# Macaron block on one core: two sorted blocks per feed-forward instead of three, the first feed-forward's last block finished inside the projection

## The edit

Each feed-forward now has two sorted blocks, described by a `Plan`. In the first feed-forward, 6 tiles are dense, in 32 units of one expert and 384 tokens (two chunks of 3 tiles, the experts outside), all in the head; the blocks have 14 and 12 tiles, which makes 71 and 63 slot tiles, 36 and 32 pairs. In the second, 8 tiles are dense in units of 512 tokens, 23 in the head and 9 in the tail, and the blocks have 14 and 10 tiles: 71 and 55 slot tiles, 36 and 28 pairs. All fronts run in the head, two steps a unit. Rows to be scattered are normalized a second time into a ring of 8 tiles. x is loaded before the later weights, and both scatter buffers are cleared after them. The rows of the first feed-forward's second block (`Late`) are gathered and combined within the projection: two tiles before its weights are cut, then two a chunk; the statistics of its first five chunks are taken during the last sorted pairs.

The diff, cut to its core:

```diff
 WGROUPS = E // WGROUP
 STAGES = 2
 BT = 8
-BLOCKS = TILES // BT
-SLOT_TILES = BT * TOP_K + E - 1
-PAIRS = (SLOT_TILES + 1) // 2
-ROWS = 2 * PAIRS * P
-N = (BLOCKS - 1) * PAIRS
+MAX_TILES = 16
 GU = 2 * INTER
 XS_RING, Y_RING, G_RING = 5, 3, 4
-OFFSETS = 17
-HEAD, TAIL = 21, 11
-ROOT_AT = {1: 7, 2: 6}
-MOMENTS_AT = 45
-FIRST, SECOND, THIRD = 2, 13, 14
-COMBINE = {1: (47, 50, 54, 57), 2: (61, 64, 68, 71), 3: (3, 6, 8, 11)}
+XN_RING, SCATTER_RING = 4, 8
+EARLY_CHUNKS = 5
+LATE_RING = 4
...
+class Front:
+
+
+    def __init__(self, first, n):
+        self.first, self.n = first, n
+        self.turns = (n + 1) // 2
+        self.slots = n * TOP_K + E - 1
+        self.pairs = (self.slots + 1) // 2
+        self.steps = self.turns + 9
+
...
+class Plan:
+
+
+
+    def __init__(self, chunks, units, head, blocks, cuts_in_head, done=None):
+        self.chunks, self.units, self.head = chunks, units, head
+        self.tail = len(units) - head
+        self.blocks = [Front(*b) for b in blocks]
+        first = chunks[0][0]
+        self.dense = Front(first, sum(n for _, n in chunks))
+        self.fronts = [self.dense] + self.blocks
+        self.before = [sum(f.n for f in self.fronts[:i]) for i in range(len(self.fronts) + 1)]
+        self.cuts_in_head = cuts_in_head
+        self.stores_before = done.pairs if done else 0
+        self.scatters_before = sum(front.n for front in done.blocks) if done else 0
+        self.gathers_before = done.blocks[0].n if done else 0
+        self.slots = [(b, p) for b, front in enumerate(self.blocks) for p in range(front.pairs)]
+        self.pairs = len(self.slots)
+        self.head_fronts = {}
+        unit = 1
+        for f, front in enumerate(self.fronts[1:], 1):
+            for r in range(0, front.steps, 2):
+                self.head_fronts[unit] = [(f, x) for x in (r, r + 1) if x < front.steps]
+                unit += 1
+        assert unit <= head
+
+    def tiles_of(self, n):
+
+        b, p = self.slots[n]
+        return 1 if 2 * p + 1 == self.blocks[b].slots else 2
+
+    def pair_base(self, b):
+        return sum(front.pairs for front in self.blocks[:b])
...
+class Late:
+
+
+    def __init__(self, nc, ctx, plan, y_stored, ys_dram):
+        front = plan.blocks[-1]
+        self.plan, self.y_stored, self.ys_dram = plan, y_stored, ys_dram
+        self.first, self.n, self.rows = front.first, front.n, front.slots * P
+        assert self.n % 2 == 0
+        self.index = ctx.enter_context(nc.sbuf_tensor("late_index", [P, self.n, TOP_K], U32))
+        self.weight = ctx.enter_context(nc.sbuf_tensor("late_weight", [P, self.n, TOP_K], F32))
+        self.row_gathered = [ctx.enter_context(nc.semaphore(f"late_gathered{i}")) for i in range(LATE_RING)]
+        self.combined = ctx.enter_context(nc.semaphore("late_combined"))
+
+    def pool_gather(self, pool, gathered, j):
+
+        if j == 0:
+            for r in range(Y_RING):
+                pool.wait_ge(self.y_stored[r], 16 * len([n for n in range(self.plan.pairs) if n % Y_RING == r]))
+        if j >= LATE_RING:
+            pool.wait_ge(self.combined, TOP_K * ((j - LATE_RING) // 2 * 2 + 2))
+        for k in range(TOP_K):
+            pool.indirect_dma_start(gathered[j // 2 % 2][:, j % 2, k, :], None, self.ys_dram,
+                                    bass.IndirectOffsetOnAxis(self.index[:, j, k:k + 1], 0),
+                                    bounds_check=self.rows - 1, oob_is_err=False
+                                    ).then_inc(self.row_gathered[j % LATE_RING], 16)
+
+    def vector_combine(self, dve, gathered, x_res, pair):
+
+        for k in range(TOP_K):
+            for j in (2 * pair, 2 * pair + 1):
+                if k == 0:
+                    dve.wait_ge(self.row_gathered[j % LATE_RING], 16 * TOP_K * (j // LATE_RING + 1))
+                else:
+                    dve.wait_ge(self.combined, TOP_K * 2 * pair + 2 * k - 1 + j % 2)
+                x = x_res[:, self.first + j, :]
+                dve.scalar_tensor_tensor(x, gathered[pair % 2][:, j % 2, k, :], self.weight[:, j, k:k + 1],
+                                         x, ALU.mult, ALU.add).then_inc(self.combined, 1)
...
+        def combine_steps():
+
+            steps, n = {}, plan.pair_base(1) + 4
+            for pair in range(blocks[0].n // 2):
+                at = n + 7 * pair // 2
+                for half in range(2):
+                    steps.setdefault(at + half, []).append((0, 2 * pair, half))
+            return steps
+
+        def tail_combine_steps():
+
+            steps = {}
+            if late is None:
+                for pair in range(blocks[1].n // 2):
+                    for half in range(2):
+                        steps.setdefault(3 + 9 * pair // 4 + half, []).append((1, 2 * pair, half))
+            return steps
+
+        slot_combines, tail_combines = combine_steps(), tail_combine_steps()
+        first_index = 1 + (blocks[0].turns + 6) // 2
+        out_at = {}
+        for m in range(len(scatter_tiles)):
+            behind = m - SCATTER_RING + 1
+            at = first_index + (m // 2 if behind <= 0 else max(4, behind * 9 // (2 * max(n for _, n in chunks)) + 2))
+            if at < HEAD:
+                out_at.setdefault(("unit", at), []).append(m)
+            else:
+                out_at.setdefault(("slot", 0), []).append(m)
+        late_tiles = out_at.pop(("slot", 0), [])
+        for j, m in enumerate(late_tiles):
+            out_at.setdefault(("slot", -1 + 5 * j // 3), []).append(m)
...
+            def scatter(m):
+                b, i = scatter_tiles[m]
+                if i == 0:
+                    pool.wait_ge(index_ready, b + 1)
+                    if x_in is not None:
+                        pool.wait_ge(xs_zeroed[b], 16 * -(-(xs_dram[b].shape[0] // P) // (2 * Y_RING)))
+                pool.wait_ge(xn_out_ready, m + 1)
+                for k in range(TOP_K):
+                    pool.indirect_dma_start(xs_dram[b], bass.IndirectOffsetOnAxis(index[b][:, i, k:k + 1], 0),
+                                            xn_out[:, m % SCATTER_RING, :], None, bounds_check=blocks[b].slots * P - 1,
+                                            oob_is_err=False).then_inc(scattered[m % SCATTER_RING], 16)
 
...
+            def normalize_out(m):
+
+                b, i = scatter_tiles[m]
+                if m >= SCATTER_RING:
+                    act.wait_ge(scattered[m % SCATTER_RING], scatters_of(m % SCATTER_RING, m))
+                act.activation(xn_out[:, m % SCATTER_RING, :], x_res[:, blocks[b].first + i, :], ACT.Identity,
+                               bias=nmr[:, b + 1, i:i + 1], scale=rstd[:, b + 1, i:i + 1]).then_inc(xn_out_ready, 1)
...
+                for m in out_at.get(("unit", k), []):
+                    normalize_out(m)
...
                                    ALU.subtract).then_inc(w_lo_ready, 1)
 
+            late.pool_gather(pool, late_gathered, 0)
+            late.pool_gather(pool, late_gathered, 1)
             cut_weights(0)
-            norm.ready.pool_root(pool, 1)
             cut_weights(1)
...
+            for c in range(CHUNKS):
                 for i in range(4):
+                    if i in (0, 2):
+                        j = 2 * c + i // 2 + 2
+                        if j < late.n:
+                            late.pool_gather(pool, late_gathered, j)
                     third(c, i)
-            for c in (CHUNKS - 2, CHUNKS - 1):
-                for i in range(4):
-                    third(c, i)
...
+            late_pairs = {1: (0,), 2: (1,), 3: (2,), 4: (3,), 5: (4, 5)}
+            for c in range(CHUNKS):
+                par = (c + 1) % 2
                 rest_of(c, 0)
-                if norms:
-                    stats(c + 2)
+                for pair in late_pairs.get(c, ()):
+                    late.vector_combine(dve, late_gathered, x_res, pair)
                 rest_of(c, 1)
-                if split:
+                if c + 1 < CHUNKS:
                     norm.vector_lo(dve, c + 1, par)
+                if EARLY_CHUNKS <= c + 2 < CHUNKS:
+                    g = c + 3 - EARLY_CHUNKS
+                    dve.wait_ge(late.combined, TOP_K * 2 * sum(len(late_pairs[k]) for k in range(1, c + 1)))
+                    steps.then(norm.ready.vector_stats(dve, x_res, (c + 2) * CHUNK_TILES, CHUNK_TILES))
+                    norm.ready.vector_variance(dve, steps, g)
...
+        plan1 = Plan(chunks=[(0, 3), (3, 3)], units=[(c, e) for e in range(E) for c in range(2)], head=2 * E,
+                     blocks=[(6, 14), (20, 12)], cuts_in_head=2)
+        plan2 = Plan(chunks=[(0, 4), (4, 4)], units=[(c, e) for c in range(2) for e in range(E)], head=23,
+                     blocks=[(8, 14), (22, 10)], cuts_in_head=1, done=plan1)
```

(154 more changed lines are left out.)

785 lines of the change are left out of this document (378 added, 407 removed).

## What the kernel has to compute

```python
# x: (4, 1024, 256) fp32 = 4096 tokens = 32 tiles of 128
x = x + 0.5 * ffn(layernorm(x))
x = x + attention(layernorm(x))        # 16 heads of 16, causal
x = x + 0.5 * ffn(layernorm(x))

def ffn(x):                             # 16 experts, top 4, hidden 256, inter 128
    probs = softmax(x @ gate_w.T)
    topk_w, topk_idx = top_k(probs, 4); topk_w /= sum(topk_w)
    scores = scatter of topk_w over the 16 experts     # zero elsewhere
    act = silu(x @ w1[e]) * (x @ w3[e])
    return sum over e of scores[:, e] * (act @ w2[e])
```

## Baseline

| | before |
|---|---|
| median of 3 runs | 1553.34 us (1551.98 to 1553.5) |
| span of the profiled execution | 1547.0 us |
| mean granted TensorE clock | 0.959 |
| PE busy | 1405.2 us (91%), 9668 matmuls |
| DVE busy | 1038.6 us (67%) |
| ACT busy | 776.2 us (50%) |
| POOL busy | 640.8 us (41%), 192 scatters, 192 gathers |
| DMA | 198.95 MB, mean 129 GB/s |

### Its profile

The page is one execution under the profiler, slowest core; times in us unless marked ns, Lnnn a source line. Parts: engine busy times, 40 slices in busy tenths (PEclk is TensorE's granted clock), DMA queues, the critical chain, the costliest instruction groups (busy, mean ns, idle before and its releaser), DMA issues. The chain is left out here.

```text
span 1547.0 us, 30284 instructions
## 1 busy us (share of the span) xinstructions
PE 1405.2 (91%) x9668; PEld 952.0 (62%) x9668; DVE 1038.6 (67%) x2828; ACT 776.2 (50%) x1317; POOL 640.8 (41%) x679
## 2 busy tenths in 40 slices
PE   4899999999978768999999999999698999999997
PEld 3777888988856622333333333333377888898886
DVE  5765636366788668888888788786167564444667
ACT  4413566555135523676566566567461245655530
POOL 3371342777644460223222232223235407077665
PEclk9999999999989967999999999999789999999999
DMA  7741566888326920353334343300131227588873
GB/s 255 246 190 59 178 201 192 263 256 247 105 59 172 226 89 1 47 72 50 43 43 65 41 63 43 42 3 2 46 105 62 95 77 247 156 259 253 252 232 109
DMA packets 159212, 198.95 MB, mean 129 GB/s; under 512 B 18180, under 2 KB 132440, under 8 KB 159064
## 3 DMA queue, kind: packets, MB, share of 16 engines
q1 hardware_dynamic: 140632, 146.67, 36.4%
q0 software_dynamic: 18432, 50.36, 10.3%
HBM read 105.21 MB, written 91.49 MB: 127 GB/s over the span
## 5 line engine op out<-in xcount | busy, mean ns | idle before, releaser
L1626 ACT ACTIVATE attn_prob<-attn_b_ps 128x1024 f32<-128x1024 f32 (+3 forms) x352 | 304.1, 870 | 204.6 <-PE attn_b_ps L1832 203.4
L505 POOL DMA_INDIRECT xs_dram<-ffn_xn,ffn_index x192 | 190.2, 990 | 253.1 <-DVE ffn_index L780 196.8
L1812 PE MATMUL attn_a_ps<-k_rows,q_rows 96*128 96x512 bf16 (+3 forms) x768 | 246.5, 349 | 23.9 <-DVEq L1664 7.3
L1677 DVE CUSTOM_DVE_ANT_0 attn_scored<-attn_a_ps,mask_wide 128x384 bf16<-128x384 f32 (+2 forms) x384 | 202.7, 556 | 43.3 <-PE attn_a_ps L1812 37.6
L519 POOL DMA_INDIRECT ffn_gathered<-ys_dram,ffn_index x192 | 195.4, 1018 | 82.5 <-issue 56.0
L1566 POOL TENSOR_SCALAR_AFFINE_SELECT attn_prob<-attn_prob 128x512 f32<-128x512 f32 x128 | 81.2, 636 | 348.6 <-ACT attn_prob L1626 346.3
L824 DVE TENSOR_TENSOR ffn_xs_lo<-ffn_xt_ps,ffn_xs_hi 128x512 fp32r<-128x512 f32 x144 | 97.7, 679 | 154.8 <-ACT ffn_xs_hi L596 154.2
L1682 DVE TENSOR_REDUCE attn_max_a<-attn_a_ps 128x1 f32<-128x512 f32 (+1 forms) x272 | 180.8, 688 | 28.8 <-PE attn_a_ps L1812 24.5
L1832 PE MATMUL attn_b_ps<-q_rows,k_rows 98*128 98x512 bf16 (+3 forms) x768 | 187.8, 333 | 0.3 <-ACT attn_prob L1626 0.3
L1856 PE MATMUL attn_o_ps<-attn_prob,attn_v_now 128*17 128x256 f32 (+1 forms) x2560 | 188.0, 367 | 0.0
L1812 PEld LDWEIGHTS attn_a_ps<-k_rows,q_rows 96*128 96x128 bf16 x768 | 69.5, 98 | 190.1 <-DVE attn_max_a L1682 70.2
(11 more groups left out here) (209 smaller groups left out, 2619.7 us busy)
## 6 DMA issues: line engine op xcount, KB each, us to landing
ffn_xs<-xs_dram SPq DMA_DIRECT2D x138, 256.0 KB, 3.5
ys_dram<-ffn_y SPq DMA_DIRECT2D x138, 256.0 KB, 2.8
xs_dram<-ffn_y SPq DMA_DIRECT2D x16, 768.0 KB, 10.9
qk_parts<-proj_cut SPq DMA_DIRECT2D x32, 384.0 KB, 3.1
k_rows<-qk_parts SPq DMA_DIRECT2D x96, 128.0 KB, 4.9
q_rows<-qk_parts SPq DMA_DIRECT2D x96, 128.0 KB, 7.4
ffn_w_stage<-in_L_ffn_w_dram SPq DMA_DIRECT2D x64, 128.0 KB, 2.4
x_res<-in_L_attn_x_dram SPq DMA_DIRECT2D x4, 1024.0 KB, 8.3
```

The source lines that it names most:

```text
L505: pool.indirect_dma_start(xs_dram[(b + 1) % 2], bass.IndirectOffsetOnAxis(index[:, b, i, k:k + 1], 0), xn[:, b % 2, i, :], None, bounds_ch ...
L1626: act.activation(prob[PROB[kt]][:, h:h + heads, prob_at(kt, kt * P):prob_at(kt, S)], b_ps[:, slot, :].rearrange("p (h t) -> p h t", h=head ...
L1677: ins = dve.tensor_tensor_reduce(out=scored[:, bank, part], in0=a_ps[:, bank, part], in1=mask_wide[:, HALF - keys:HALF], scale=1.0, scalar ...
L1812: ins = pe.matmul(a_ps[:, bank, i * keys:end], q_rows[q][0:SROWS, h0 + i, qt * P:(qt + 1) * P], k_rows[q][0:SROWS, h0 + i, first:first + k ...
```

## Forecast, written ahead of the run

TensorE was taken to bound both feed-forwards. The projection starting 42 us earlier, less 20 us charged there, plus 17 us saved in the second feed-forward, gave 39 us saved: 1515 us, range 1494 to 1536.

## On the chip

New time over old: 1.022, so slower.

The changed kernel takes 1584.53 us (median of 4 runs, 1582.87 to 1587.43) against 1552.66 before: 1.022 times as long, 95% interval 1.0197 to 1.0243. It is 32 us slower.

What follows compares the result with a forecast made beforehand.

Steps and rivals of the forecast that it cites:

- The sorted stages get shorter by fewer slot tiles: Both feed-forwards: 68 pairs at 3.2 us from near 184 to near 400 us; second, 64 pairs for 72 save 29 us.
- The projection costs 20 us more than before: Projection: first five chunks at least 13 us each against 11 to 12, two tiles gathered before weight cuts 8 us; 20 charged.
- The chunk's sum: Projection, GpSimd: 48 gathers of 1.02 us beside 32 subtractions of 1.3 us make the first five chunks at least 13 us each.
- The first head grows by 27 us: First feed-forward: units 106 us, the other 64 us grow to about 78; sorted pairs begin near 184 us instead of 157.1.
- The second head grows by 17 us: Second feed-forward: 23 head units and 24 routed tiles cost 17 us more than 21 and 16.
- The last tail saves 4 to 6 us: Second feed-forward's end: 40 gathers at 1.02 us and the last combination, about 52 us with the store, against 58.
- Nothing moves between the projection and the second feed-forward: Between projection and second feed-forward: the forecast's sum has no term for this stretch.
- The slower way that was named: Near 1560 us if routing chains and scatter ring stall TensorE 40 us more in both heads and projection surcharge doubles; slower 0.07.

## Review

### Why the prediction was wrong

The forecast was 1515 us, 39 us faster; measured were 1584.5, 32 us slower.

The main cause of the measured outcome is the issue of the last block's gathers by GpSimd in a place that hides less than half of them. Before, 32 gathers of the first feed-forward's last block started between 392.1 and 436.0 us, while TensorE worked on 11 dense units (busy for all of 400 to 430 us). The change does away with these units and puts 48 gathers into the projection, ahead of and between the subtractions by which GpSimd makes the third bf16 part of q and k, and which the projection waits for. With the gathers and the 48 additions of their rows left out of the projection the kernel took 1548.5 us instead of 1584.5: 36 us for that work, where the whole loss is 32. With the additions alone left out it took 1582.8 (one run), so the gathers are nearly all of the price. With the same gathers and additions ahead of the projection, and nothing beside them, it took 1610.9. The second cause is packing: two routing steps of a 14-tile front per dense unit in VectorE's order leave TensorE idle. With the same steps spread over more units the kernel took 1569.6, and with both edits 1534.6, which is below the 1553.8 of the kernel before in the same runs.

Point by point:

- **The sorted stages get shorter by fewer slot tiles.** Right in kind, and a little too small. The first was forecast at about 216 us and took 210.9, after 229.5. The second was to save 29 us and saved 30.8, from 230.0 to 199.2; that forecast doesn't follow from its own rate, as eight pairs at 3.2 us are 26.
- **The projection costs 20 us more than before.** This step failed most. The forecast had the projection start near 403 us, and so its last third-part subtraction near 530; that started at 579.6. From the last turned activation to it, 161.3 us passed instead of about 131. Eight of the 20 us were for gathers ahead of the cutting of the weights, and these were enough: TensorE waited 9.8 us for the cut weights with them, and 3.4 us at the same place without. Some 12 were left for the chunks, and the chunks cost 33: the 32 subtractions stretched over 125.1 us, against 91.7 before and 92.7 with the late work left out. The chunk's sum took a gather at 1.02 us, its busy time. The row it rested on had the rest beside it: 28.4 us of "issue" ahead of 96 gathers, 0.30 us each. At 1.30 us, eight gathers and four subtractions of 1.15 take 15.0 us, not 13. That is two of the five us that were missing in the first chunks (18 us for 13). The forecast also added up engines one by one. In the trace the waits form a ring: a gather waits for the additions that free its buffer (2.3 us a chunk), the norm of a later chunk waits for a square root that stands behind gathers in GpSimd's order (5.5 and 8.7 us at 518 and 541 us), and TensorE waits for the norm. The late additions of the chunks began 18, 18, 25 and 23 us apart, where 13 were forecast. A part that the forecast left out has nothing to do with gathers: TensorE waited 13.9 us for the projection's first norm, with the late work and without it, against 7.1 before. No run tried why.
- **The first head grows by 27 us.** It grew by 50.3. The units were sized right, 108 us for 32 of them against 106 forecast. What was mis-sized is the part ascribed to start and routing, 78 us forecast and 99 measured by the same split (207.4 less 32 x 3.38). The miss is idle time: up to the first turned activation TensorE was busy for 127.6 us before and 155.4 after, and idle for 29.5 and 52.0. Three quarters of the tokens also leave VectorE less time: before, a unit of 4.5 us held a product and four additions, 0.69 + 4 x 0.44 = 2.4 us, which left 2.0; now a unit of 3.4 us holds 0.56 + 3 x 0.45 = 1.9 us, which leaves 1.5. Into that go, two to a unit, steps that grew with the tiles: scores from 2.1 to 3.3 us, experts from 2.1 to 2.9. With the steps spread over more units 13.8 of the 23 us that were missed came back. Two waits of TensorE were left with them spread: 6.1 us for the second front's norm (11.9 with two steps a unit), and 8.1 us ahead of the first front's first transposition, at 28 to 36 us, where 14 tiles' statistics and a 2.7 us square root on GpSimd come first. The kernel before had no such wait there; no run took it away.
- **The second head grows by 17 us.** 25.4 measured, by the same packing (a wait of 11.9 us for the second front's norm). With the steps spread over more units this head shrank by only 1.4 us, as the first block's 56 scatters, one every 1.3 us, then ended with the last of the units, and TensorE waited 5.7 us for the scattered rows. This limit was not in the forecast.
- **The last tail saves 4 to 6 us.** It cost 7.2. Again the gather's pitch (start to start): 40 gathers at 1.02 us would last 41 us, but the first starts at 1522.6 us and the last at 1575.3, while TensorE was done near 1562. The step was right in kind (gathers set the end) and 12 us short.
- **Nothing moves between the projection and the second feed-forward.** The forecast put this at nothing, without a reason; it was 10 us more. With the late work left out this stretch is 591.9 us instead of 597.4, so 5.5 us belong to that work; loads of q and k rows wait for buffers which the late rows hold; this is argued and was not tried by itself. Of the other 4.5 us the trace shows 4.3 on VectorE, from the end of attention's last addition to the end of the first router (20.8 us before, 25.1 after); 2.3 of them are the statistics of 14 tiles instead of 8.
- **The slower way that was named**, 40 us more of stalls in the heads by longer routing chains and by the eight-tile scatter ring, and a doubled surcharge in the projection, had 7 in 100 and was put near 1560 us. Routing chains and surcharge are what happened, the heads 32 us and the projection 30 us over the forecast; the ring is not, as ScalarE never waited for it in either head. The gather's pitch could have been read in the profile before.

The granted clock is a part of the heads' bill: after the hole at 86 to 96 us it was 0.50 until about 102 us. It is not a cause by itself: with the routing steps spread and the late work left out, its mean was 0.937 against 0.959 before, and the kernel was the faster one. The Trainium skill, TensorE: Matmul & The Clock Gate, Part 1, gives the clock as 1.2 GHz when the engine has been idle and 2.4 GHz when it has been busy; this trace agrees, with matmuls of 384 columns at 0.52 us in the slow stretch and 0.34 us in the fast one.

### What to carry to other kernels

Price a gather or scatter on GpSimd by its pitch, the start of the next one less its own start, and not by its busy time; here the difference, 0.30 us of 1.30, stood in the idle column as "issue". When a stage is taken away because its matrix work is cheaper elsewhere, list what it hid: here a dense tail hid 32 gathers, and 48 of them then set the pace of the next stage. When the units of a loop are made smaller, the slack of a side engine shrinks with them (VectorE's from 2.0 to 1.5 us a unit), so side work has to be cut into steps that fit the new slack and not the old one.

### What the runs showed of the hardware

- In a row, gathers of 128 rows of 1 KB started 1.30 to 1.35 us apart on GpSimd, and scatters 1.28 to 1.33; 1.00 us (gathers) and 0.97 (scatters) are shown as busy, by the median. From issue to landing the medians are 3.5 to 3.7 us and 2.4. The Trainium skill, Perfetto Trace Analysis, DMA Instruction - SWDGE (GPSIMD), says that such an instruction's shown end is the writing of its descriptors and not the end of the transfer. The trace agrees: a gather is shown for 1.0 us and lands, by the median, 3.5 us after its issue.
- VectorE operations with two SBUF inputs were held up beside GpSimd's own elementwise work. Eight late additions took 5.96 us at 460 us and 3.25 at 522, where GpSimd waited. Of the first eight, one took 3.19 us, from 462.0 to 465.2, across two subtractions of GpSimd (462.6 to 464.9); the others took 0.48 each, those beside gathers too. And an operation on 14 elements per partition, 0.17 us elsewhere with 12, took 2.30 beside a GpSimd subtraction of 2.35:

```profile
30.79 2.35 POOL L631 TENSOR_TENSOR ffn_w_lo<-ffn_w_stage,ffn_w_hi 128x1024 fp32r<-128x1024 f32 x1
30.86 2.30 DVE L851 TENSOR_TENSOR moments_fix<-moments_root 128x14 f32<-128x14 f32 x1 [2.13 <-POOL moments_root L626]
```

The Trainium skill, SBUF - State Buffer, SBUF: two separate sides, says that VectorE and GpSimd share one pair of ports, which one instruction holds to its end while the other blocks. These two rows agree with it: the small operation ends as GpSimd's does, at 33.1 us. It was not a main cause here: leaving the additions out took 1.7 us off the whole time, and 7.9 off the stretch that they stand in.
